# Second expert product accumulated in one block of 128 columns, copied out by VectorE instead of summed from two halves

**Profile.** The page is one execution under the profiler, slowest core; times in us unless marked ns, Lnnn a source line. Parts: engine busy times, 40 slices in busy tenths (PEclk is TensorE's granted clock), DMA queues, the critical chain, the costliest instruction groups (busy, mean ns, idle before and its releaser), DMA issues.

```text
span 623.0 us, 27605 instructions
## 1 busy us (share of the span) xinstructions
PE 514.1 (83%) x11284; PEld 364.6 (59%) x11284; DVE 414.4 (67%) x1144; ACT 270.9 (43%) x482; POOL 185.9 (30%) x273
## 2 busy tenths in 40 slices
PE   2289999999999999999999999999765402999960
PEld 1135566666666766776677777776465401777750
DVE  5556777778756666777766666664667490899963
ACT  1023343443435444555455555555632101677740
POOL 4511112111121222221111111110128783576660
PEclk9999999999999999999999999999965555999995
DMA  9712111011112222222212212111001111222219
GB/s 277 296 35 62 44 51 61 30 59 38 53 49 68 75 81 79 76 76 76 63 52 68 69 53 69 59 59 33 7 2 34 42 34 44 57 74 70 70 52 269
DMA packets 56173, 44.66 MB, mean 72 GB/s; under 512 B 6704, under 2 KB 53552, under 8 KB 55840
## 3 DMA queue, kind: packets, MB, share of 16 engines
q1 hardware_dynamic: 53536, 34.66, 18.6%
q0 software_dynamic: 2272, 4.67, 2.1%
q10 hardware_dynamic: 288, 4.19, 1.6%
HBM read 14.64 MB, written 16.28 MB: 50 GB/s over the span
## 4 chain that ended last, share of the span: by engine, by line
PE 59%; DVE 11%; POOL 9%; issue 7%; DMA 6%; ACT 4%; SPq 3%; POOLq 0%; DVEq 0%; ACTq 0%
PE psum L842 19%; PE psum L905 8%; POOL slots L395 7%; PE psum L891 6%; PE psum L962 6%; PE psum L849 5%; DVE mrow L567 3%; PE psum L970 3%; DMA apart<-qkT 3%; PE psum L954 2%; PE psum L922 2%; PE psum L1061 2%; SPq L303 2%; DVE hs_lo L812 2%; ACT hs L526 2%
## 5 line engine op out<-in xcount | busy, mean ns | idle before, releaser
L567 DVE TENSOR_REDUCE mrow<-psum 128x16 bf16<-128x1024 f32 x96 | 117.5, 1224 | 109.1 <-PE psum L842 108.6
L430 ACT ACTIVATE probT<-psum 128x1024 f32<-128x1024 f32 x96 | 98.3, 1024 | 104.5 <-PE psum L891 104.5
L842 PE MATMUL psum<-apart,qkT 32*64 32x256 f32 x3072 | 135.3, 403 | 6.1 <-ACT probT L430 2.5
L891 PEld LDWEIGHTS psum<-own,mrow 64*64 64x64 bf16 x3072 | 56.0, 107 | 37.3 <-issue 37.3
L364 POOL TENSOR_TENSOR veps<-mom,eps 128x2 f32<-128x2 f32 x48 | 10.0, 208 | 220.7 <-DVE mom L598 220.7
L842 PEld LDWEIGHTS psum<-apart,qkT 32*64 32x64 f32 x3072 | 46.6, 131 | 42.8 <-issue 24.1
L905 PEld LDWEIGHTS psum<-probT,vb 128*18 128x18 f32 x3072 | 45.0, 97 | 38.5 <-issue 36.6
L891 PE MATMUL psum<-own,mrow 64*64 64x64 bf16 x3072 | 66.6, 194 | 0.0
L905 PE MATMUL psum<-probT,vb 128*18 128x64 f32 x3072 | 61.6, 221 | 1.7 <-ACT probT L430 1.7
L377 POOL TENSOR_TENSOR x<-x,rows 128x256 f32<-128x256 f32 (+1 forms) x32 | 24.3, 759 | 101.1 <-DVE xn L637 98.6
L962 PE MATMUL psum<-xT,wqkv 128*128 128x256 f32 x160 | 44.8, 396 | 2.5 <-ACT xT L466 2.5
(11 more groups left out here) (134 smaller groups left out, 968.5 us busy)
## 6 DMA issues: line engine op xcount, KB each, us to landing
apart<-qkT SPq DMA_DIRECT2D x192, 64.0 KB, 1.9
slots<-zero SPq DMA_DIRECT2D x48, 193.5 KB, 3.2
w<-in_w ACTq DMA_DIRECT2D x2, 2048.0 KB, 14.0
xs<-slots SPq DMA_DIRECT2D x39, 64.5 KB
ctxT<-in_ctx SPq DMA_DIRECT2D x16, 128.0 KB, 2.7
y<-results SPq DMA_DIRECT2D x4, 512.0 KB, 6.0
out_x<-y SPq DMA_DIRECT2D x4, 512.0 KB, 5.0
results<-ys,result_row POOLq DMA_INDIRECT x39
```

Of the source, the lines that this page charges most:

```text
L430: nc.scalar.activation(probT[:, t, :], kq_ps, ACT.Exp, scale=SCALE).then_inc(a_exp, 1)
L567: nc.vector.tensor_reduce(mrow[:, t, :], qk_ps.rearrange("p (h s) -> p h s", h=HEADS), AX.X, ALU.max).then_inc(d_max, 1)
L842: last = mm(ps[64 * b:64 * b + 64, bank * 512 + later * 256:bank * 512 + later * 256 + 256], qkT[of, par, which, tok(t, b)], apart[of, par ...
L891: last = mm(kq_ps[of, h * SEQ:(h + 1) * SEQ], mrow[of, t, h:h + 1].broadcast_to([64, SEQ]), own[of, :], start=False, stop=True, skip_group ...
```

**Old kernel.**

- median of 3 runs: 624.39 us (624.2 to 628.36)
- the profiled execution's own time: 624.87 us
- its span in the trace: 623.0 us
- PE / PEld / DVE / ACT / POOL busy: 514.1 / 364.6 / 414.4 / 270.9 / 185.9 us
- mean granted TensorE clock: 0.927
- expert stage: first input tile landed to last scatter issued: about 525 to 604 us of the span

**Reference program.**

```python
logits = xf @ gate_w + gate_b
one_hot = jax.nn.one_hot(jnp.argmax(logits, axis=-1), E, dtype=xf.dtype)
h = jax.nn.gelu(jnp.einsum('td,edh->teh', xf, w1), approximate=True)   # d=128, h=512
y = jnp.einsum('teh,ehd->ted', h, w2)                                  # second product
out = jnp.einsum('te,ted->td', one_hot, y)
```

**Modification.** The large part of h is multiplied with the large and with the small part of w2 in two matmuls of 128 columns in place of one of 256, and all three matmuls of a chunk accumulate into the same 128 columns of PSUM. VectorE then reads 128 columns and copies them, where it read 256 and added them in pairs.

```diff
@@ VectorE
-                    nc.vector.tensor_reduce(ys[:, q, :], psum[:, 3 + q, 0:2 * DIM].rearrange("p (k d) -> p d k", k=2),
-                                            AX.X, ALU.add).then_inc(e_y, 1)
+                    nc.vector.tensor_copy(ys[:, q, :], psum[:, 3 + q, 0:DIM]).then_inc(e_y, 1)
@@ TensorE
                     for c in range(CHUNKS):
                         chunk = slice(c * P, (c + 1) * P)
                         both = w2_both[:, bass.ds(2 * col + c * 2 * DIM, 2 * DIM)]
-                        mm(psum[:, 3 + q, 0:2 * DIM], hs_hi[:, q, chunk], both, start=c == 0, stop=False,
-                           skip_group_check=True)
-                        last = mm(psum[:, 3 + q, 0:DIM], hs_lo[:, q, chunk], both[:, 0:DIM], start=False,
-                                  stop=c == CHUNKS - 1, skip_group_check=True)
+                        into = psum[:, 3 + q, 0:DIM]
+                        mm(into, hs_hi[:, q, chunk], both[:, 0:DIM], start=c == 0, stop=False)
+                        mm(into, hs_hi[:, q, chunk], both[:, DIM:2 * DIM], start=False, stop=False)
+                        last = mm(into, hs_lo[:, q, chunk], both[:, 0:DIM], start=False, stop=c == CHUNKS - 1)
                     last.then_inc(e_down, 1)
```

**Forecast.** The prediction took a chain of waits, 3.81 us for two tiles, to bound the expert stage, with no engine full; about 1.3 us gained on VectorE and 1.3 us lost on TensorE sum to nil: 624.4 us, range 620.5 to 628.5.

**Effect.** Change in run time: +2.4%.

The changed kernel took 640.92 us (median of 4 runs, 639.26 to 643.62) against 626.31 us of the kernel before in the runs beside it: a ratio of 1.0238, 95% interval 1.0177 to 1.0299. It is slower by some 15 us. The profiled span went from 623.0 to 640.2 us.

What follows compares the result with a forecast made beforehand.

Steps and rivals of the forecast that it cites:

- VectorE's read-out gets 0.13 us shorter: Expert stage, VectorE: reading 128 instead of 256 elements a partition saves 0.13 us a tile, 5.2 us for 39 tiles.
- The 1.3 us of gain: Expert stage: a quarter of the 5.2 us read-out saving, counted only where VectorE delays the next part of h.
- the columns stay the same: TensorE, second product: each chunk loses 56 ns of columns and gets a matmul of 56 ns back.
- the extra weight loads mostly hide: TensorE, second product: one more weight load a chunk, 97 ns each, overlapped with the matmuls so far.
- the extra instruction with a register offset: TensorE, second product: one more a chunk; with the load 15 to 20 ns a chunk, about 1.3 us lost over 19.5 rounds.
- a round of two tiles: Expert stage: chain of waits through second product, next first product, GELU and VectorE's parts of h, 3.81 us.
- Its strongest way to slower: TensorE: four unhidden 97 ns loads add 0.39 us a second product, 7.6 us, ending at 632 us; slower by over 1%: 0.09.

**Why the prediction was wrong.**

Where the kernel before was given one more address instruction a chunk, by pointing a matmul at the small part of w2, with no matmul or load more, it took 639.5 us, 1.0213 of the kernel before; the change has 1.0238.

Point by point:

- The prediction said that VectorE's read-out gets 0.13 us shorter and that this hardly lies on the path. Right: it went from 418 to 283 ns, and the kernel before with VectorE's copy and nothing else of the change took 0.999 of its time (0.9961 to 1.002). The 1.3 us of gain that it counted are too small to tell by this interval.
- It said that the columns stay the same and that the extra weight loads mostly hide. Right: without the extra address instructions, matmuls of 128 columns with a load each started about 56 ns apart.
- It named the extra instruction with a register offset, and put it together with the load at 15 to 20 ns a chunk, 0.07 us a tile, with no row for that price. This is the step that failed: the change cost 0.409 us a tile, 102 ns a chunk.
- It let only half of that count, because a round of two tiles (TensorE, ScalarE, VectorE and back) holds one second product. This failed with it, as it holds only while the round sets the pace. After the change TensorE's own stream did: from 541 to 595 us all but 0.6% of the chain of waits is TensorE, and every step pays. Even at 0.125 us for each of four address instructions, 19.5 rounds would have lost 9.75 us; 15.55 were measured over 38 steps.
- Its strongest way to slower, weight loads that do not hide, 632 us, had the right engine but the wrong instruction and was 9 us short.
- It counted from 624.39 us, the median of three runs; the four beside the changed kernel gave 626.31. So 1.9 us of the miss are in what it started from.

The sum, worked out afterwards: in the changed kernel a step takes 2.32 us, from one start of the second product at 557.20 us to the next at 559.52, with 16 address instructions. Four fewer at 0.125 us give 1.82 us, an estimate of what TensorE's stream needed before, beside the 1.909 us a tile that the round took. So the slack was about 0.09 us, the addition 0.50, and the difference of 0.41 us over 38 steps is 15.6 us; 15.55 were measured. As this starts from the step measured after, it is no check by itself. The trace before gives the slack on its own: from 541 to 595 us TensorE was busy for 51.28 of 54 us, and 2.72 us idle over some 28.3 tiles are 0.096 us a tile.

The trace before had the price in it, in the first product, where each chunk has two address instructions. TensorE's timeline of the kernel before (L1046 to L1048 are the three matmuls of a chunk; L1046 and L1048 need a new address):

```profile
569.93 0.22 PE L1046 MATMUL psum<-xs_hi,apart 128*128 128x128 f16 x1
569.99 0.22 PE L1047 MATMUL psum<-xs_lo,apart 128*128 128x128 f16 x1
570.05 0.22 PE L1048 MATMUL psum<-xs_hi,apart 128*128 128x128 f16 x1
570.14 0.23 PE L1046 MATMUL psum<-xs_hi,apart 128*128 128x128 f16 x1
570.20 0.22 PE L1047 MATMUL psum<-xs_lo,apart 128*128 128x128 f16 x1
570.26 0.23 PE L1048 MATMUL psum<-xs_hi,apart 128*128 128x128 f16 x1
570.39 0.23 PE L1046 MATMUL psum<-xs_hi,apart 128*128 128x128 f16 x1
```

Equal matmuls start about 0.06 us apart at first. Then one comes 0.09 us and another 0.13 us after its neighbour though no wait is recorded. The reading that fits: the work queued up during the wait ahead of the second product (0.26 us at 568.98 us) is used up, and the stream runs at the pace of its address instructions; no run shows the queue itself. A chunk at that pace takes 0.25 us, not 0.17. The busy share does not show this: a record of 0.22 us is longer than such a gap, so the 51.28 of 54 us count the gaps as busy.

**What to carry to other kernels.**

Where operands are addressed through a register, count the distinct addresses in an engine's program, not only its matmuls, loads and columns; a wide matmul that covers two neighbouring operands saves one of them. Look at the starts of equal matmuls: gaps between them without a wait can mean, as here, that the instruction stream is the limit, and then an added instruction is paid for beyond what slack there is. An engine can be close to setting the pace while the chain of waits still runs through the others: here TensorE's stream needed 1.82 of 1.909 us a tile, an estimate.

**What the runs showed of the hardware.**

- An address instruction on TensorE costs about 0.12 us of its stream where the stream is the limit. The columns of the matmuls run beside it: in the kernel before with an address instruction for every matmul it was 0.12 to 0.13 us from start to start, after a matmul of 256 columns (0.11 us by itself) as after one of 128 (0.06 us).
- After TensorE has waited, matmuls start about 56 ns apart for a while, address instructions or not, and then the distances grow to 0.12 us an address; the likely reading is that the stream ran ahead during the wait and the stock was used up. The Trainium skill, "Perfetto Trace Analysis", section "Sequencer Loop", says that a sequencer pushes engine instructions into a queue and starts executing control instructions in its microcode. The trace fits this, with about 56 ns a matmul after a wait and 0.12 us an address later.
- With the stream at its limit, four matmuls and four weight loads a step more cost next to nothing. The kernel before with the wide matmul split in two took 1.0244 of its time, and with one matmul pointed at a new address instead, 1.0213, both at 16 address instructions a step.
